# The convolution's first stage in four 64x64 tiles, its window stored in exchanged halves, and the casting weight loads spread over the filter's groups

### What does this kernel compute?

```python
def ffn(x, wg, wu, wd):        # weights int32 * (1/127)
    h = silu(x @ wg.T) * (x @ wu.T)
    return h @ wd.T
x = x + 0.5 * ffn(layernorm(x), wg, wu, wd)
n = 4096
xf, tf = rfft(layernorm(x), n=2 * n, axis=1), rfft(t, n=2 * n, axis=0)
x = x + irfft(xf * tf, n=2 * n, axis=1)[:, :n]
x = x + 0.5 * ffn(layernorm(x), wg, wu, wd)
```

### Which lines change?

An s1 unit now covers 16 channels (8 of the lower half, 8 of the upper), so a group has 8 units, and a unit stands behind every second unit of i1. Its 32 matmuls go round four 64x64 tiles. For this the window is kept in two halves of 64 channels, and the upper half is loaded with its two sets of 64 rows exchanged, in three loads for one. Stores to `s_win` now write runs of 64 channels where they wrote 128. A unit fills both PSUM pairs and is copied out by two copies; ScalarE takes units 0 to 4, VectorE units 5 to 7. In the filter, GpSimd issues one casting weight chunk a group (gate, up in turn, groups 0 to 6) where it issued two in groups 0 to 2 and one in group 3.

```diff
@@ -24,7 +24,7 @@
 NHT = HID // P
 NGRP = NCH
 NFFT, NS, NR = 12288, 48, 96
-S1E = P // 8
+S1E = P // 16
 S2E = 12
 NCK = 4
 CKW = 32 * 2 * NS
@@ -78,7 +78,7 @@
         self.s_w = {k: d("s_w" + k, [P, NHT * DIM], BF16, kind="Internal").ap() for k in "gud"}
         self.s_that = d("s_that", [NGRP, P, 2 * NS * P], BF16, kind="Internal").ap()
         self.s_x1 = d("s_x1", [NGRP, P, 64, P], BF16, kind="Internal").ap()
-        self.s_win = d("s_win", [NGRP, P, 64, P], BF16, kind="Internal").ap()
+        self.s_win = d("s_win", [NGRP, 2, P, 64, 64], BF16, kind="Internal").ap()
         self.s_x2 = d("s_x2", [NTILE, P, DIM], BF16, kind="Internal").ap()
         self.place()
@@ -169,10 +169,8 @@
             g.dma_start(out=self.twin[:, :], in_=self.tw[grp, :, :]).then_inc(self.t_in, 16)
             if grp == 0:
                 self.load_x(g, 0)
-            if grp < WCH:
-                self.cast_weight(g, "g", grp)
-                if grp < WCH - 1:
-                    self.cast_weight(g, "u", grp)
+            if grp < 2 * WCH - 1:
+                self.cast_weight(g, "gu"[grp % 2], grp // 2)
         g.wait_ge(self.th_out, 16 * NGRP)
         self.cast_weight(g, "u", WCH - 1)
         self.load_x(g, 1)
...
@@ -336,9 +332,14 @@
         for q in range(WCH):
             sy.dma_start(out=self.w["u"][:, q * n:(q + 1) * n], in_=self.s_w["u"][:, q * n:(q + 1) * n]
                          ).then_inc(self.w_back["u"][q], 16)
-    def load_win(self, sy, grp):
-        sy.dma_start(out=self.win[:, :], in_=self.s_win[grp, :, :, :].rearrange("p j c -> p (j c)")
-                     ).then_inc(self.win_in, 16)
+    def load_win(self, sy, grp, j0=0, j1=64):
+
+
+        for h, to, frm, rows in ((0, 0, 0, P), (1, 0, 64, 64), (1, 64, 0, 64)):
+            a = 64 * 64 * h
+            sy.dma_start(out=self.win[to:to + rows, a + 64 * j0:a + 64 * j1],
+                         in_=self.s_win[grp, h, frm:frm + rows, j0:j1, :].rearrange("p j c -> p (j c)")
+                         ).then_inc(self.win_in, 16)
     def load_that(self, sy, n):
         grp, ck = n // NCK, NCK - 1 - n % NCK
@@ -360,8 +361,8 @@
             self.s2_tensor(t, grp)
             for e in range(I1E):
                 self.i1_unit(t, grp, e)
-                if grp + 1 < NGRP:
-                    self.s1_unit(t, grp + 1, e)
+                if grp + 1 < NGRP and e % 2 == 0:
+                    self.s1_unit(t, grp + 1, e // 2)
             self.i2_tensor(t, grp)
         self.ffn_tensor(t, "f3")
@@ -451,30 +452,31 @@
     def s1_unit(self, t, grp, e):
-        winv = self.win.rearrange("p (j c) -> p j c", j=64)
+
+        winv = self.win.rearrange("p (h j c) -> p h j c", h=2, j=64)
         if e == 0:
-            t.wait_ge(self.win_in, 16 * (grp + 2))
+            t.wait_ge(self.win_in, 48 * (grp + 2))
             if grp == 0:
                 t.wait_ge(self.fs["f1"]["ev"], 8 * NBLK)
             else:
                 t.wait_ge(self.c_x2, I2E * (grp - 1))
-        pb = self.pair[2 + e % 2]
-        if e >= 2:
-            self.wait_b(t, grp, e - 2)
-        for c in range(8 * e, 8 * e + 8):
-            o = (c % 8 // 4) * 512 + c % 4 * NR
-            for l in (0, 1):
-                ins = t.matmul(pb[64 * l:64 * l + 64, o:o + NR], winv[64 * l:64 * l + 64, :, c],
-                               self.f[64 * l:64 * l + 64, :], start=True, stop=True,
-                               tile_position=(64 * l, 64 * l))
+        if e:
+            self.wait_b(t, grp, e - 1)
+        for c in range(8):
+            o = (c // 4) * 512 + c % 4 * NR
+            for h in (0, 1):
+                for l in (0, 1):
+                    r = 64 * (l ^ h)
+                    ins = t.matmul(self.pair[2 + h][64 * l:64 * l + 64, o:o + NR], winv[r:r + 64, h, :, 8 * e + c],
+                                   self.f[r:r + 64, :], start=True, stop=True, tile_position=(r, 64 * l))
         ins.then_inc(self.c_s1, 1)
     def wait_b(self, eng, grp, e):
-        if e < 10:
-            eng.wait_ge(self.c_bs, 10 * grp + e + 1)
+        if e < 5:
+            eng.wait_ge(self.c_bs, 10 * grp + 2 * e + 2)
         else:
-            eng.wait_ge(self.c_bv, 6 * grp + e - 9)
+            eng.wait_ge(self.c_bv, 6 * grp + 2 * (e - 5) + 2)
     def s2_tensor(self, t, grp):
         Bv = self.B.rearrange("p (a k c) -> p a k c", a=3, c=P)
...
@@ -706,9 +707,10 @@
     def last_units(self, v, grp):
-        for e in range(10, S1E):
+        for e in range(5, S1E):
             v.wait_ge(self.c_s1, S1E * grp + e + 1)
-            self.s1_copy(v.tensor_copy, self.B, e, self.pair[2 + e % 2]).then_inc(self.c_bv, 1)
+            for h in (0, 1):
+                self.s1_copy(v.tensor_copy, self.B, 8 * h + e, self.pair[2 + h]).then_inc(self.c_bv, 1)
         v.wait_ge(self.c_bv, 6 * (grp + 1))
         v.wait_ge(self.c_bs, 10 * (grp + 1))
         self.negate(v, self.B, self.c_neg)
...
@@ -760,8 +763,8 @@
             z = I1E - 1 - e
             s.copy(self.Z[0:NR, :].rearrange("p (n c) -> p n c", c=P)[:, :, 8 * z:8 * z + 8],
                    self.pair[e % 2][0:NR, :].rearrange("p (c n) -> p n c", c=8)).then_inc(self.c_z, 1)
-            if grp + 1 < NGRP and e < 10:
-                self.s1_unit_scalar(s, grp + 1, e)
+            if grp + 1 < NGRP and e % 2 == 0 and e < 10:
+                self.s1_unit_scalar(s, grp + 1, e // 2)
```

More of the change, by code:

```diff
@@ L272, in ffn_sync @@
                     sy.wait_ge(s["o%d" % slot], 16 * ((4 * (NBLK - 1) - slot + 2) // 3))
-                sy.dma_start(out=self.win[:, 0:60 * P], in_=self.s_win[0, :, 0:60, :].rearrange("p j c -> p (j c)")
-                             ).then_inc(self.win_in, 16)
+                self.load_win(sy, 0, 0, 60)
                 for n in range(3):
@@ L283, in ffn_sync @@
                         sy.wait_ge(s["l2"], j + 1)
-                        sy.dma_start(out=self.s_win.rearrange("g p j c -> p j g c")[:, j, :, :],
+                        sy.dma_start(out=self.s_win.rearrange("g h p j c -> p j (g h) c")[:, j, :, :],
                                      in_=self.ln[:, (k // 2) * DIM:(k // 2 + 1) * DIM].rearrange(
-                                         "p (g c) -> p g c", g=NGRP)).then_inc(s["last"], 16)
+                                         "p (g c) -> p g c", g=2 * NGRP)).then_inc(s["last"], 16)
                     sy.dma_start(out=self.s_x1.rearrange("g p j c -> p j g c")[:, j, :, :],
@@ L306, in store_ln2 @@
             sy.wait_ge(s["l2"], m + 1)
-            sy.dma_start(out=self.s_win.rearrange("g p j c -> p j g c")[:, m, :, :],
-                         in_=self.lnout[m % 3].rearrange("p (g c) -> p g c", g=NGRP)).then_inc(s["o%d" % (m % 3)], 16)
+            sy.dma_start(out=self.s_win.rearrange("g h p j c -> p j (g h) c")[:, m, :, :],
+                         in_=self.lnout[m % 3].rearrange("p (g c) -> p g c", g=2 * NGRP)).then_inc(s["o%d" % (m % 3)], 16)
     def conv_sync(self, sy):
@@ L312, in conv_sync @@
         sy.wait_ge(s["last"], 64)
-        sy.dma_start(out=self.win[:, 60 * P:], in_=self.s_win[0, :, 60:64, :].rearrange("p j c -> p (j c)")
-                     ).then_inc(self.win_in, 16)
+        self.load_win(sy, 0, 60, 64)
         sy.wait_ge(s["down"], 8 * NBLK)
@@ L516, in i2_tensor @@
         if grp + 1 < NGRP:
-            self.wait_b(t, grp + 1, S1E - 2)
             self.wait_b(t, grp + 1, S1E - 1)
@@ L730, in scalar_program @@
         s.wait_ge(self.w_dump, 16 * 3 * WCH)
-        for e in range(10):
+        for e in range(5):
             self.s1_unit_scalar(s, 0, e)
@@ L748, in s1_unit_scalar @@
         s.wait_ge(self.c_s1, S1E * grp + e + 1)
-        self.s1_copy(s.copy, self.B, e, self.pair[2 + e % 2]).then_inc(self.c_bs, 1)
+        for h in (0, 1):
+            self.s1_copy(s.copy, self.B, 8 * h + e, self.pair[2 + h]).then_inc(self.c_bs, 1)
     def conv_scalar(self, s, grp):
```

### What does the profiler show before the change?

How to read it: one execution, slowest core, us unless ns; L and a number is a source line. 1 busy time by engine, 2 the same in 40 slices (tenths; PEclk the granted TensorE clock), 3 DMA queues, 4 the chain that set the end, 5 groups by cost and what they waited for, 6 DMA issues and landing times.

```text
span 4818.6 us, 68377 instructions; the slowest of 8 cores (4803.0 to 4818.6 us)
## 1 busy us (share of the span) xinstructions
PE 4589.7 (95%) x27904; PEld 2339.0 (49%) x27904; DVE 1626.7 (34%) x2916; ACT 846.9 (18%) x1185; POOL 67.0 (1%) x80
## 2 busy tenths in 40 slices
PE   4689999999999999999899869999999999999999
PEld 3554444444444444444788734444444444444444
DVE  4543333333333333333566632222222222222221
ACT  2421111111111111111565511111111111111111
POOL 0000000000000000000000000000000000000000
PEclk7689999999999999999898879999999999999999
DMA  9665321111111111112455541111111111111100
GB/s 185 170 136 143 85 36 36 36 36 36 36 36 36 33 32 33 32 33 86 155 160 162 168 157 36 36 35 36 36 36 36 35 36 36 36 36 36 36 27 18
DMA packets 323938, 312.81 MB, mean 65 GB/s; under 512 B 273328, under 2 KB 273584, under 8 KB 314544
## 3 DMA queue, kind: packets, MB, share of 16 engines
q1 hardware_dynamic: 306544, 230.84, 16.5%
q0 software_dynamic: 17088, 77.60, 8.5%
HBM read 190.96 MB, written 127.93 MB: 66 GB/s over the span
## 4 chain that ended last, share of the span: by engine, by line
PE 92%; DVE 2%; DMA 2%; SPq 1%; ACT 1%; issue 1%; DVEq 0%; ACTq 0%; POOLq 0%
PE pair L448 28%; PE pair L429 27%; PE pair L436 27%; PE pair L467 3%; SPq L236 1%; PE pair L508 1%; PE pair L528 1%; PE pair L509 1%; ACT yh L756 1%; PE pair L399 1%; PE pair L400 1%; PE pair L491 1%; PE pair L492 1%; PE pair L386 1%; DMA s_that<-tX 0%
## 5 line engine op out<-in xcount | busy, mean ns | idle before, releaser
L429 PE MATMUL pair<-xnT,wg_sb 128*128 128x512 bf16 x6144 | 1454.2, 380 | 43.7 <-DMA xnT<-ln 40.9
L436 PE MATMUL pair<-xnT,wu_sb 128*128 128x512 bf16 x6144 | 1452.6, 379 | 0.0
L448 PE MATMUL pair<-wd_sb,hid 128*128 128x512 bf16 x6144 | 1331.3, 379 | 0.0
L636 DVE TENSOR_TENSOR hid<-hid,pair 128x512 bf16<-128x512 bf16 x768 | 528.5, 688 | 1707.7 <-PE pair L436 1684.5
L744 ACT ACTIVATE hid<-pair 128x512 bf16<-128x512 f32 x768 | 458.7, 597 | 3491.3 <-PE pair L429 3480.8
L429 PEld LDWEIGHTS pair<-xnT,wg_sb 128*128 128x128 bf16 x6144 | 601.4, 98 | 770.4 <-issue 47.3
L436 PEld LDWEIGHTS pair<-xnT,wu_sb 128*128 128x128 bf16 x6144 | 601.7, 98 | 726.4 <-issue 2.7
L448 PEld LDWEIGHTS pair<-wd_sb,hid 128*128 128x128 bf16 x6144 | 601.2, 98 | 724.9
L670 DVE SCALAR_TENSOR_TENSOR res<-pair,xb 128x512 f32<-128x512 f32 x128 | 88.6, 692 | 575.6 <-PE pair L448 575.6
L658 DVE SCALAR_TENSOR_TENSOR xb<-pair,xb 128x512 bf16<-128x512 f32 x128 | 88.5, 692 | 480.8 <-PE pair L448 480.8
L467 PE MATMUL pair<-f_sb,win 64*64 64x96 bf16 x2048 | 137.7, 280 | 16.1 <-DMA win<-s_win 14.7
(11 more groups left out here) (46 smaller groups left out, 1677.1 us busy)
## 6 DMA issues: line engine op xcount, KB each, us to landing
out<-res SPq DMA_DIRECT2D x128, 256.0 KB, 2.0
s_that<-tX SPq DMA_DIRECT2D x8, 3072.0 KB, 10.8
T<-s_that SPq DMA_DIRECT2D x32, 768.0 KB, 4.4
xb<-xw POOLq DMA_DIRECT2D x16, 1024.0 KB, 11.2
s_x<-xb SPq DMA_DIRECT2D x64, 256.0 KB, 2.3
x<-s_x POOLq DMA_DIRECT2D x8, 2048.0 KB, 9.7
s_x<-x POOLq DMA_DIRECT2D x32, 512.0 KB, 6.3
xb<-s_x SPq DMA_DIRECT2D x16, 1024.0 KB, 5.8
```

The costliest lines, as they stand in the source:

```text
L429: ins = t.matmul(pg[q][:, :], wg[:, ht, c, :], xt[:, c, :], start=(c == 0), stop=(c == NCH - 1))
L436: ins = t.matmul(pu[q][:, :], wu[:, ht, c, :], xt[:, c, :], start=(c == 0), stop=(c == NCH - 1))
L448: ins = t.matmul(pd[k % 4][:, :], hid[:, hc, tt * P:(tt + 1) * P], wd[:, hc, dh * 512:(dh + 1) * 512], start=(hc == 0), stop=(hc == NHT - 1))
L636: v.tensor_mul(h, h, self.pb[2 + ht % 2][:, :]).then_inc(s["hid"], 1)
```

### What were the times without the change?

| what | value |
|---|---|
| time, median of 3 runs | 4973.77 us (4864.8 to 5068.66) |
| the profiled execution's own time | 4820.39 us |
| its span, slowest core | 4818.6 us |
| TensorE matmuls, busy | 4589.7 us, 95% |
| s1 matmuls (L467), busy | 137.7 us, 2048 of them |
| filter's first matmuls (L386), idle ahead of them | 72.2 us |
| DMA share, 0 to 100, 100 to 200, 200 to 300 us | 1.00, 0.74, 0.43 |
| DMA share, 2300 to 2400 us | 0.48 |

### What happened to the run time?

New time over old: 0.9771, so faster.

| | before | after |
|---|---|---|
| timed runs compared | 4864.8, 4866.89 us | 4752.7, 4757.17 us |
| the profiled execution's own time | 4820.39 us | 4752.71 us |
| first matmul of f1 | 288.33 us | 258.92 us |
| first matmul of the convolution | 2294.86 us | 2267.14 us |
| first matmul of f3, and the wait for transposes ahead of it | 2823.74, 40.94 us | 2756.80, 38.50 us |

The ratio is 0.9771, with a 95% interval of 0.9742 to 0.9799: faster by 2.3%. Executions in which a die ran at a lower clock (before up to 5068.66 us, after one of 5099.82) are left out of every comparison.

A forecast was written before the change was run, and what follows sets the result against it. It took TensorE to bound the convolution's loop, then ScalarE for the first ten i1 units. Convolution gains of 29 us less 6 and 2, plus the filter's 25, were summed as 45 us less; forecast 4890 us, between 4770 and 5005.

The forecast's parts named there:

- both sources: Forecast gains: the convolution's loop, 29 us over seven overlapped groups before losses, and the filter's spread casts, about 25 us.
- the sum: Whole kernel: convolution and filter gains less the first group's and store and load losses, 45 us less, about 1%.
- a period of some 30 us throughout saves about 25 us: Filter: with casts spread out, every group's period is some 30 us, saving about 25 us.
- Casts that had piled up held the early groups.: Filter: piled-up casts kept GpSimd 53.76 us before group 4's window and 28.30 before group 5's.
- In four tiles an s1 unit of 32 should then take about 1.1 us.: Convolution's loop: 32 s1 matmuls in four tiles take about 1.1 us instead of twice 1.09.
- The rival of the prediction: Convolution: tiles sharing rows cannot load strided weights side by side, s1 keeps its pitch, 4990 us; slower given 0.04.
- ScalarE becomes the bound of the first ten i1 units ... about 3.7 us: Convolution's loop: two copies of 1.01 us and two of 0.80 make about 3.7 us with gaps.
- the last six units: Convolution's loop, last six i1 units: TensorE's 3.1 us with gaps holds, saving 3 x 0.9 us a group.
- The first group's loss: Convolution's first group: about 6 us lost, because a unit fills both pairs and matmuls and copies alternate.
- The 2 us put down for smaller stores and split loads: In front of the convolution's first group: smaller store runs and split loads cost perhaps 2 us.
- 29 less 6 and 2: Convolution: 29 us gained over seven overlapped groups, about 6 lost in the first group, perhaps 2 on stores and loads.

### Why was the prediction wrong?

**Measured and predicted.** The time fell by 2.3%, from about 4865 to about 4753 us; forecast were 1%, 4890 us and a range from 4770. Direction and both sources were right; one source was sized at a third of what it was. The 4890 does not follow from the sum either: 45 us less than the fastest timed run of before, 4864.8, is 4820.

**The main cause.** In the filter of the kernel before, casting weight chunks were still queued on the DMA engines when SyncE issued the transposes for the first feed-forward. Together the two crawled. In an execution of 4865.11 us the four transposes took 116.32 us on the slowest core, where they take 5.39 with the casts spread; a window that GpSimd had issued among the casts landed 89.6 us later, TensorE waited 75.2 us for it, and no matmul ran from 100 to 150 us. Spreading the casts alone gave a ratio of 0.9832, about 82 us. Moving the transposes alone to a later group, with no cast moved, gave 0.986, about 68 us. So it is the meeting of the two that costs, and moving either out of the other's way gives most of it back. The four tiles alone gave 0.9915, about 41 us.

**The step that failed: "a period of some 30 us throughout saves about 25 us".** This is the filter's term of the sum; it measured about 82 us. It took the filter of the one profile at hand as the filter of every execution, and put what the transposes do beside the casts at nothing. Between profiles the gain was 29.4 us, so the arithmetic was fair; but that profile was a mild case. The time is that of the slowest core, and how long casts and transposes hold each other differs from core to core: the transposes took 50.40 to 117.19 us in one execution. The sign was in front of the forecast: the fastest timed run of before was 4864.8 us, 44 us over the profiled 4820.39. The forecast laid the whole spread of the timed runs over its range instead of asking which stage could make it. After the change the profiled execution and the two timed runs compared with it agree within 5 us.

**"Casts that had piled up held the early groups."** Right as to what, incomplete as to how. In the first profile of before, the 53.76 us that GpSimd sat ahead of group 4's window held a wait of TensorE of 27.3 us for a copy, which waited for a filter store, which stood behind the transposes on SyncE. On the three long cores of the execution of 4865.11 us that chain cost at most 7.7 us, and a window itself came 72 to 78 us late. Transposes beside the casts are behind both.

The Trainium skill, "DMA: Bandwidth & Descriptors", section "Rules for kernel authors", says that a transpose beside ordinary DMAs "needs nothing". That is about correct data, and no run here speaks against it; as to time, the trace shows 0.84 us a packet of the transposes beside the casts and 0.018 without. The Trainium skill, on the same page, section "Queues, rings and completion order", says that a DMA engine takes turns among its queues packet by packet. From 100 to 150 us the trace counts 1162 packets of transposes and 117 of casts, and both crawling (28 GB/s together, where casts, windows and stores without transposes made 208 GB/s). The rule alone does not explain that.

**"In four tiles an s1 unit of 32 should then take about 1.1 us."** Right: 1.20 to 1.24 us, against 2.00 in two tiles. The rival of the prediction, that tiles sharing rows cannot load their weights side by side and the matmuls keep their pitch, has fallen. The Trainium skill, "TensorE: Matmul & The Clock Gate", section "Part 3: Packing small matmuls — row/col tiling", says that weight loads overlap running matmuls only where the row group differs. Taken alone, it suggests that four tiles on the same two halves of the rows gain little over two. The time does not bear that out, and the measurement decides: 32 matmuls, each with its own load of 64 columns, took 1.24 us in four tiles and 2.00 in two.

**"ScalarE becomes the bound of the first ten i1 units ... about 3.7 us."** Right as to the engine, too long by 0.5 us: a step of two i1 units and one s1 unit takes 3.2 us, because copies that follow each other at once overlap (two of 0.80 us in 1.50, the next starting after 1.39). In the last six units, forecast at 3.1 us of TensorE, the steps took 3.3 to 3.6 in the first two groups of the loop, and TensorE waited for VectorE's copies there. The first group's loss was as forecast: 25.6 us for 19.4 from its first s1 matmul to its first s2 matmul, so 6. The 2 us put down for smaller stores and split loads do not show: the wait for the window ahead of that first matmul was 14.43 us after and 14.69 before. Net of the wait for transposes ahead of f3, the convolution went from 487.9 to 451.2 us, 37 us, where 29 less 6 and 2, so 21, were forecast. This term too was small, by 16 us; the filter's was small by 57.

### What carries over to other kernels?

Where the timed runs are all longer than the profiled one, look for a stage whose length differs from execution to execution, and compare the cores of one execution in it: the slowest core sets the time, and a mild profile hides the price. Keep queued casting loads off the stretch in which DMA transposes run; here both slowed, and with them a window in the casts' queue and the stores in the transposes'. Before tiling small matmuls further, price the PSUM copies that follow them: here they took over as the bound as soon as 32 matmuls of the loop fell from twice 1.09 to 1.20 us.

### What did the runs show of the hardware that was not expected?

The pitch of the s1 matmuls hardly follows TensorE's granted clock. Windows of before, TensorE alone (stretch, length, busy us (count), granted clock, DMA share, GB/s), first the first group's s1 units, then a stretch of the loop:

```profile
2294.00:2312.00 18.00, 15.73 (x255) 0.50 0.66 221
...
2380.00:2412.00 32.00, 29.42 (x473) 1.00 0.51 167
```

At 0.50, which is 1.2 GHz, 32 matmuls in two tiles took 2.00 us; at 1.00, 2.4 GHz, 16 took 1.09. In four tiles it was 1.24 us for 32 at 0.50 and 1.20 at 1.00. Of what was varied, the number of tiles taken in turn set the pitch, not the clock, and not the stride of the weight columns either, which was halved in the run with larger units in two tiles without any effect (2.00 us again). Why the tiles set it, and what bounds the pitch of one tile, stays open.

It also stays open why transposes and casts slow each other so much, and why by so different amounts from core to core; the runs show only that each is quick without the other (5.39 us for the four transposes; 208 GB/s on the DMA engines while casts ran without transposes).
